# Another order of TensorE's work in the last two blocks of a graph kernel on one Trainium2 core

### What is the reference?

```python
m = x[src]; h = typed_linear(m, W_w, etype)            # 8 edge types
emb = segment_sum(h, dst)
x = layernorm(x + elu(emb + x @ W_res + b_res))

def gcn_conv(x, W, b):                                  # D^-1/2 (A+I) D^-1/2 (x @ W) + b
    h = x @ W
    norm = dis[s] * dis[d]
    return segment_sum(h[s] * norm[:, None], d) + b
h = relu(batch_norm(gcn_conv(x, W1, b1), g1, be1))
h = relu(batch_norm(gcn_conv(h, W2, b2), g2, be2))
h = relu(gcn_conv(h, W3, b3))
h = gcn_conv(h, W3, b3)
out = layernorm(x + h)
```

### What does the change do?

Source 21 (`NB - 4`) is taken from the end of block 23 and done in the last block, after its third edge tile, its high half before `embed(23)` and its low half after it. The 64-column chunk 6 of sources 0 to 21 moves from the middle of the last block to behind its last edge tile. `embed(24)` then comes ahead of source 22, which came first before. Of chunk 5 the sources 0 to 7 are done ahead of the final wait (`HELD` 8), which were 0 to 17. Of source 23 only chunks 0 and 1 are done ahead of the final wait, and chunk 6 of sources 22 and 23 is left to `finish_chunk`. No computation is added or left out.

```diff
-HELD = 18
+HELD = 8
@@
-            def early_chunks(s):
-
-                for half in range(2):
-                    for c in range(EARLY):
+            def early_chunks(s, halves=(0, 1), chunks=range(EARLY)):
+
+                for half in halves:
+                    for c in chunks:
@@ source(q), the round of block 23
-                        s = DONE + min(q, 2)
-                        if q == 3:
-                            pe.wait_ge(k_yl, s + 2)
+                        s = DONE + q
@@ work(j, na), in the loop over edge tiles
+                    if i == B_ENDS and last:
+                        early_chunks(NB - 4, [0])
                     if i == (B_ENDS if last else 4 if late else 6) and not first:
                         embed(j - 1, late)
                     if i == B_ENDS and last:
+                        early_chunks(NB - 4, [1])
                         residual_turn(j, True)
-                        late_chunk(NCH - 1, range(0, NB - 3))
                         finish_y(j - 2, late)
...
-                    if i == 16 and late:
+                    if i == 16 and late and not is_at(j, NB - 2) and not last:
                         source(3)
@@ behind the last block
-            pe.wait_ge(k_yl, NB - 1)
+            late_chunk(NCH - 1, range(0, NB - 3))
+            embed(NB - 1, True)
             early_chunks(NB - 3)
-            embed(NB - 1, True)
-            late_chunk(NCH - 2, range(0, 5))
             finish_turn(NB - 2, True)
-            late_chunk(NCH - 2, range(5, 8))
+            late_chunk(NCH - 2, range(0, 2))
             finish_y(NB - 2, True)
-            late_chunk(NCH - 2, range(8, 14))
+            late_chunk(NCH - 2, range(2, 5))
             finish_turn(NB - 1, True)
-            late_chunk(NCH - 2, range(14, 17))
+            late_chunk(NCH - 2, range(5, 6))
             finish_y(NB - 1, True)
-            late_chunk(NCH - 2, range(17, HELD))
-            early_chunks(NB - 2)
-            late_chunk(NCH - 1, [NB - 3, NB - 2])
+            early_chunks(NB - 2, chunks=range(2))
+            late_chunk(NCH - 2, range(6, HELD))
             pe.wait_ge(k_yl, NB + 1)
@@ q == 0
                     for c in range(EARLY):
-                        finish_chunk(c, [NB - 1], bank=bank_of(c, 0))
+                        finish_chunk(c, range(NB - 1 if c < 2 else NB - 2, NB), bank=bank_of(c, 0))
                     finish_chunk(NCH - 2, range(HELD, NB), bank=bank_of(NCH - 2, 0))
-                    finish_chunk(NCH - 1, [NB - 1], bank=bank_of(NCH - 1, 0))
+                    finish_chunk(NCH - 1, range(NB - 3, NB), bank=bank_of(NCH - 1, 0))
```

### What did one profiled run look like?

How to read it: one execution, slowest core, us unless ns; L and a number is a source line. 1 busy time by engine, 2 the same in 40 slices (tenths; PEclk the granted TensorE clock), 3 DMA queues, 4 the chain that set the end, 5 groups by cost and what they waited for, 6 DMA issues and landing times.

```text
span 823.0 us, 17656 instructions
## 1 busy us (share of the span) xinstructions
PE 672.7 (82%) x4412; PEld 407.4 (50%) x4412; DVE 476.6 (58%) x2221; ACT 282.3 (34%) x537; POOL 410.3 (50%) x428
## 2 busy tenths in 40 slices
PE   0287888888877777776698889798999999989994
PEld 0154555555555555555555555463554455444542
DVE  6856999999999998999653323325101511151145
ACT  2131555555555545545422222231301111021125
POOL 6777777777777777777777777720000000000000
PEclk9995888888888888899799999999999999999998
DMA  7412211222112221222122122211000000000022
GB/s 187 141 54 59 61 59 57 57 57 58 57 57 59 59 57 57 60 59 58 55 63 60 56 59 57 62 56 54 0 0 0 1 0 1 0 0 1 0 80 83
DMA packets 30678, 41.20 MB, mean 50 GB/s; under 512 B 9661, under 2 KB 21882, under 8 KB 30514
## 3 DMA queue, kind: packets, MB, share of 16 engines
q0 software_dynamic: 13712, 27.55, 11.8%
q1 hardware_dynamic: 15196, 11.09, 4.6%
q10 hardware_dynamic: 1734, 2.14, 1.0%
HBM read 35.68 MB, written 5.06 MB: 50 GB/s over the span
## 4 chain that ended last, share of the span: by engine, by line
PE 43%; POOL 30%; issue 12%; DVE 7%; DMA 5%; ACT 2%; SPq 0%; DVEq 0%; ACTq 0%; POOLq 0%
POOL R L971 29%; PE acc L1699 18%; PE acc L1593 6%; PE acc L1731 5%; DMA R<-scaled_rows,row_col 4%; PE acc L1535 2%; PE pst L1485 2%; PE pst L1685 2%; PE acc L1562 1%; DVE R L1312 1%; DMA A<-in_x_dram 1%; DVE R L1310 1%; POOL A L1846 1%; PE acc L1542 1%; DVE R L818 1%
## 5 line engine op out<-in xcount | busy, mean ns | idle before, releaser
L971 POOL DMA_INDIRECT R<-scaled_rows,row_col x399 | 384.7, 964 | 121.7 <-issue 117.1
L1593 PE MATMUL acc<-R 128*128 128x384 f16 (+13 forms) x1402 | 215.3, 287 | 55.8 <-DMA R<-scaled_rows,row_col 49.3
L1312 DVE TENSOR_SCALAR R<-iota,key_col 128x125 f16<-128x125 f16 x625 | 173.3, 283 | 0.0
L1310 DVE TENSOR_SCALAR R<-iota,lo_col 128x128 f16<-128x128 f16 x625 | 162.5, 265 | 13.6 <-PE acc L1562 8.3
L1593 PEld LDWEIGHTS acc<-R 128*128 128x128 f16 x1402 | 110.9, 106 | 96.5 <-issue 30.4
L1321 DVE TENSOR_SCALAR R<-iota,rel_col 128x384 f16<-128x384 f16 x416 | 135.6, 337 | 36.3 <-PE acc L1593 34.0
L1699 PE MATMUL acc<-A,Yhl 128*128 x784 | 150.6, 353 | 0.0
L1105 ACT ACTIVATE A<-acc 128x500 f32 (+2 forms) x157 | 91.5, 584 | 154.7 <-PE acc L1562 153.6
L1562 PE MATMUL acc<-R 128*128 128x125 f16 x625 | 112.7, 248 | 27.0 <-DVE R L1312 19.4
L818 DVE SCALAR_TENSOR_TENSOR Yhl<-pst,dcc,Yhl 128x128 f32 (+1 forms) x81 | 23.5, 346 | 167.9 <-ACT Yhl L1158 142.2
L1699 PEld LDWEIGHTS acc<-A,Yhl 128*128 x784 | 69.9, 98 | 77.9
(11 more groups left out here) (189 smaller groups left out, 530.0 us busy)
## 6 DMA issues: line engine op xcount, KB each, us to landing
R<-scaled_rows,row_col POOLq DMA_INDIRECT x399
x_rows<-U SPq DMA_DIRECT2D x25, 64.0 KB
R<-degree_roots SPq DMA_DIRECT2D x1, 1600.0 KB, 6.3
U<-in_x_dram SPq DMA_DIRECT2D x24, 64.0 KB
out_dram<-A SPq DMA_DIRECT2D x6, 256.0 KB, 2.8
A<-in_x_dram ACTq DMA_DIRECT2D x2, 420.0 KB, 5.3
scaled_rows<-A SPq DMA_DIRECT2D x2, 420.0 KB
A<-in_x_dram ACTq DMA_DIRECT2D x2, 360.0 KB, 7.0
```

The costliest lines, as they stand in the source:

```text
L971: pool.indirect_dma_start(out=where[0:n, i, :], out_offset=None, in_=rows[:, :], in_offset=bass.IndirectOffsetOnAxis(ap=index[0:n], axis=0 ...
L1310: nc.vector.tensor_scalar(aoh[:, t % AHS, 0:P], iota16[:, 0:P], lo_col[:, bass.ds(c, 1)], None, ALU.is_equal)
L1312: nc.vector.tensor_scalar(aoh[:, t % AHS, P:P + KEYS], iota16[:, 0:KEYS], key_col[:, bass.ds(c, 1)], None, ALU.is_equal).then_inc(k_ao, 1)
L1593: v = nc.tensor.matmul(acc[:, h % 2, (c0 - HALF * h) * T:(c1 - HALF * h) * T], rows[:, i, part * F:(part + 1) * F], oh[:, i % OHS, (c0 - b ...
```

### What were the times without the change?

| what | value |
|---|---|
| median of 3 runs | 824.94 us (824.53 to 825.14) |
| the profiled execution | 824.94 us, span 823.0 us |
| mean granted TensorE clock | 0.913 of full speed |
| PE busy | 672.7 us, 82% of the span |
| POOL busy | 410.3 us, 50% |
| DVE busy | 476.6 us, 58% |

### What did the forecast say?

TensorE was taken to bound the reordered stretch and, in VectorE's place, the first convolution's end. Gains of 0.7 (order) and 1.1 us (clock) sum to 1.8, less 0.3, giving 823.4 us, between 822.2 and 825.0.

### What happened to the run time?

New time over old: 0.9976, so close to no change.

The changed kernel takes 822.08 us (median of 21 executions, 818.95 to 824.35); the kernel before, taken again beside it, 824.17 us (21 executions, 820.95 to 826.19). The ratio is 0.9976 with a 95% interval of 0.9964 to 0.9987, so the change gains 0.24%, or 2.1 us (1.1 to 3.0). A duration inside a trace is read to 0.01 us, but it is that of one execution.

A forecast was written before the change was run, and what follows sets the result against it.

The forecast's parts named there:

- the new order: End of the first convolution: TensorE ends near 571.5, VectorE's chunks 5 and 6 at 573.3 instead of 573.98, gaining 0.7 us.
- the clock at the second convolution: Start of second convolution: under 1 us of idling instead of 3.27 keeps full clock, 4.8 instead of 5.9 us, gaining 1.1.
- took off 0.3: Last blocks: 0.3 us deducted because idling at 536 may hold the clock low through the moved work.
- the term that was mis-sized: Last block: the last tile's end at 547.4 instead of 548.66, about 1.2 us earlier.
- The rest of the step: Behind the last tiles: 50 matmuls (10.8 us) after the final wait, chunk 6 1.3, VectorE wait 1.3, VectorE 1.9 more.
- its rival: Last blocks: half clock until 542.5 costs 1.7 us, second convolution starts slow anyway, 825.9 us; chance of slower 0.12.

### Why was the prediction near in size and wrong in one step and one omission?

The main cause of the measured gain of 2.1 us (824.17 to 822.08, interval 1.1 to 3.0) is TensorE's clock where later convolutions begin, and not an earlier end of the first. At the second convolution 1.1 us were gained between the two traces: the change leaves more of TensorE's work behind the final wait, its idle ahead of that convolution is 0.92 us instead of 3.27, and the clock stays at 2.4 GHz; at the fourth, which no line of the change touches, 1.2 us. Part of the idle ahead of a convolution is filled with useless matmuls, whose result nobody reads. With ten more of them ahead of the second convolution and the old order of all other work, the kernel before took 821.51 us beside 823.98. With ten fewer of them in the changed kernel 823.14 us were measured, 1.1 us below the kernel before (0.1 to 2.1), and by the medians about half of the gain was gone.

**The forecast of 823.4 us (822.2 to 825.0) was 1.3 us too high and missed its range by 0.1.** Its difference, 1.5 us, lies inside the measured interval of 1.1 to 3.0. The forecast counted from 824.94 us, a median of three; 21 executions gave 824.17, and single ones spread over 5 us. So 0.77 us of the miss is the base, and the other 0.55 us is a gain larger than forecast. The forecast summed 0.7 for the new order and 1.1 for the clock at the second convolution and took off 0.3; the two traces show -0.44, +1.11 and, at the fourth convolution, +1.17 that the sum did not have. A step that missed on the slow side was outweighed by a piece left out, so that the size came out near by luck.

**The step that failed: the new order was to bring the batch statistics 0.7 us earlier.** They came 0.44 us later: 38.80 us behind the gather that completes the last block's first batch, where it was 38.36. The sum said that without source 21's ten matmuls in block 23 TensorE would only wait for rows it waited for anyway, and that the moved work would run at full clock. The wait came (1.26 us where some 2 were expected), and the rows landed 2.57 us behind the gather, as forecast. But with the engine idle for them the clock stayed at 1.2 GHz until about 541.7 us, while the kernel before had 2.4 GHz back at about 539.3 (by the granted clock of half-microsecond windows; it fell at about 534.8 in the changed kernel, behind 2.41 us of waiting for earlier rows, and at about 535.9 in the kernel before, behind 2.56 us). Five matmuls of source 21 took 2.20 us instead of 1.1, and the tiles ahead of them 2.10 instead of 1.17. The last tiles ended only 0.25 us earlier where 1.2 was forecast, and this is the term that was mis-sized. The rest of the step held: from the last tiles to the statistics it took 26.0 us where 25.9 was forecast and 25.3 was measured before, with 1.44 us of waiting for VectorE's normalised rows where 1.3 was estimated. With source 21 put back and all else of the change kept, the statistics came 38.30 us behind the gather, 0.5 us earlier than with it moved, and the kernel took 821.48 us. The forecast had named this fall as its rival and had taken off 0.3 us for it; it came in all three traces with the new order of the blocks.

**The step that held: the clock at the second convolution is worth 1.1 us.** TensorE's work on the first convolution now ends at 571.9 us, the useless matmuls run until 575.1, and 0.92 us of idling are left where it was 3.27. The clock stays at 2.4 GHz (granted 1.00 from 577 to 579 us, before 0.50) and the piece takes 4.80 instead of 5.91 us. The Trainium skill says on its page "TensorE: Matmul & The Clock Gate", in "What's actually happening", that TensorE is throttled by default and that activity releases the throttle. The trace agrees, with 0.50 after 3.27 us of idling and 1.00 after 0.92. The part of the change that brings this about is the tail: with the part behind the last block alone the kernel took 820.64 us.

**What the forecast left out: the start of the fourth convolution.** TensorE idles there for 0.64 and 1.47 us in both kernels. The kernel before then ran six matmuls in 2.76 us, the changed one in 1.46, and the piece took 1.17 us less, 5.53 to 4.36. With 0.6 us of that idle filled in the kernel before, nothing else changed, it took 822.46 us beside 823.95, so taking it away gained 1.3 us (0.3 to 2.2), and the fall is probably usual there; why the changed kernel's trace has none is not shown. It is not tied to the second convolution: with nine more useless matmuls ahead of the third convolution, which put the fourth off by 0.4 us, the changed kernel began the second at full clock and the fourth at half in its traced execution, the slowest of 12. The same page and section of the Trainium skill call the activity window "free-running", so that it doesn't reset when the kernel starts. The traces agree so far that the clock hangs on more than the kernel's own code: block 23 and its ten matmuls, unchanged, took 3.82, 3.77, 3.29, 2.32 and 2.32 us in five traced executions (in one of the last two the rows also came early, behind 0.99 us of waiting).

**A measure over all executions.** The mean granted clock of 43 executions of the kernel before, those timed beside the experiments, is 0.9080, of the 21 of the changed kernel 0.9108, with a standard error of 0.0011 on the difference. Over 822 us, 0.0028 more is 4.6 us less at half clock (0.0028 x 822 x 2), which is worth up to 2.3 us where TensorE sets the pace. That is enough for the whole gain, though two standard errors either way reach from 0.5 to 4.1 us.

**What stays open** is how much of the 2.1 us each of the two places gives on average. At the fourth convolution a trace has a fall or none, 1.17 us apart, and how often each kernel meets it was not settled. Nor does all of the evidence on the new order agree. By the traces it only loses: 38.8 to 39.0 us from the gather to the statistics in three traces with it, 38.3 to 38.4 in three that kept source 21 in block 23 and ran its matmuls wholly or partly at half clock, 36.5 and 37.0 in two that ran them at full clock. So the last blocks are a third place where an execution can win or lose over 1 us by these traces, and none of the three with source 21 moved won it. Yet the changed kernel with fewer useless matmuls, at half clock in both places in its trace, was 1.1 us faster than before; its interval reaches down to 0.1 us, and no cause for a gain in it was found.

### What carries over to other kernels?

Where TensorE waits at a boundary, look at what runs behind the wait as well as at the wait: 3.27 us of idling cost 1.1 us more behind it, and ten matmuls without use, or real work held back until then, took that away. Moving work out of a stretch where the engine waits for data can turn a short fall of the clock into a long one, and then the moved work is paid for at half clock. When single executions spread over 5 us, take the size of a step from a piece of the trace between two fixed instructions, counted from the last event that the change can't touch, and widen the range by what the median before may be off.

### What did the runs show of the hardware that was not expected?

- Idling in two pieces, 0.64 and 1.47 us with one short matmul pair between them, was followed by half clock in three traced executions (before, the changed kernel with fewer useless matmuls, and the one with the delay) and by full clock in four with the same instructions. With only the 1.47 us left it stayed full in the one trace that was taken. The three traced executions with the fall took 824.94, 825.22 and 826.03 us, the five without it 820.50 to 822.84.
- In block 23 an idle of 2.40 to 2.56 us was followed by half clock in six of seven traces, and by full clock in the seventh with 2.40 us. In the eighth, with 0.99 us, the clock stayed full.
